# Second attention of a small language-model tower: the value products of two key blocks issued together at every second step

**Trace summary.** One profiled execution on the slowest core, in us unless ns is written; L12 is line 12 of the kernel. 1 busy time (PEld: TensorE's weight loads), 2 busy tenths in 40 slices (PEclk: granted clock), 3 DMA queues, 4 the chain that ended last, 5 costly groups with the idle time before them and its releaser, 6 DMA issues.

```text
span 1252.2 us, 14748 instructions
## 1 busy us (share of the span) xinstructions
PE 1076.8 (86%) x5540; PEld 619.6 (49%) x5540; DVE 816.2 (65%) x1192; ACT 629.4 (50%) x769; POOL 484.4 (39%) x244
## 2 busy tenths in 40 slices
PE   2557999999999999989999975998888888957998
PEld 2446545545545555445554674533333333336888
DVE  4754677787687777787766354878888887625000
ACT  2344545544555455445544314257777766835333
POOL 3130767667757766766677226140000000004200
PEclk9889999999999999999999987979999999987999
DMA  5934111111211111212111005702112111000000
GB/s 138 124 89 147 34 43 39 55 47 31 67 26 51 54 38 44 59 28 57 27 50 26 9 28 192 237 1 74 42 40 74 40 39 39 10 24 1 26 14 13
DMA packets 45314, 68.11 MB, mean 54 GB/s; under 512 B 11238, under 2 KB 32041, under 8 KB 45017
## 3 DMA queue, kind: packets, MB, share of 16 engines
q1 hardware_dynamic: 32700, 60.89, 18.3%
q10 hardware_dynamic: 12544, 6.29, 1.7%
HBM read 26.15 MB, written 20.45 MB: 37 GB/s over the span
## 4 chain that ended last, share of the span: by engine, by line
PE 65%; DVE 23%; ACT 5%; issue 3%; SPq 2%; POOL 1%; DMA 1%; ACTq 0%; DVEq 0%; POOLq 0%
PE PS L1286 13%; PE PS L1237 7%; PE PS L1445 7%; DVE MC L1047 6%; DVE MC L954 6%; PE PS L1395 6%; PE PS L1271 5%; PE PS L1205 4%; PE PS L1272 4%; PE PS L1553 4%; DVE RQ L967 3%; PE PS L1516 3%; PE PS L1340 2%; DVE WL L935 2%; PE PS L1172 1%
## 5 line engine op out<-in xcount | busy, mean ns | idle before, releaser
L577 POOL TENSOR_TENSOR PA<-PA 128x1024 f32<-128x1024 f32 x140 | 332.1, 2372 | 101.0 <-ACT PA L730 91.6
L954 DVE TENSOR_REDUCE MC<-PS 128x1 f32<-128x1024 f32 x192 | 233.4, 1216 | 134.0 <-PE PS L1237 133.3
L730 ACT ACTIVATE PA<-PS 128x1024 f32<-128x1024 f32 x192 | 196.7, 1026 | 179.8 <-PE PS L1272 179.7
L1047 DVE TENSOR_REDUCE MC<-PS 128x1 f32<-128x512 f32 x384 | 238.2, 682 | 48.9 <-PE PS L1395 48.7
L790 ACT ACTIVATE PA<-PS 128x1024 f32<-128x1024 f32 x192 | 194.4, 1024 | 62.6 <-PE PS L1431 60.8
L1286 PE MATMUL PS<-PA,V 128*64 128x512 f32 x768 | 186.2, 605 | 0.4 <-ACT DRO L712 0.3
L1395 PE MATMUL PS<-QK 64*128 64x512 f32 x384 | 142.6, 463 | 39.8 <-DVE MC L1047 27.9
L1271 PE MATMUL PS<-QK 128*128 128x512 f32 x384 | 161.0, 419 | 0.2 <-ACT QK L705 0.2
L1237 PE MATMUL PS<-QK 128*128 128x512 f32 x384 | 128.1, 415 | 37.1 <-DVE MC L954 37.1
L1272 PE MATMUL PS<-QK 128*128 128x512 f32 x384 | 152.0, 396 | 0.0
L540 POOL COPY BIG<-BIG 128x256 f32<-128x256 f32 x12 | 4.8, 400 | 352.3 <-ACT BIG L664 352.3
(11 more groups left out here) (165 smaller groups left out, 1359.1 us busy)
## 6 DMA issues: line engine op xcount, KB each, us to landing
QK<-QK SPq DMA_DIRECT2D x48, 256.0 KB, 2.9
VD<-BIG ACTq DMA_DIRECT2D x16, 384.0 KB, 3.3
V<-VD SPq DMA_DIRECT2D x12, 512.0 KB, 3.9
DRO<-RQ SPq DMA_DIRECT2D x192, 32.0 KB, 1.8
QK<-QI SPq DMA_DIRECT2D x12, 512.0 KB, 3.8
QK<-KI SPq DMA_DIRECT2D x12, 512.0 KB, 4.7
KI<-PA SPq DMA_DIRECT2D x12, 384.0 KB, 5.1
QI<-QK SPq DMA_DIRECT2D x6, 384.0 KB, 4.0
```

Source lines behind the costliest of these rows:

```text
L577: nc.gpsimd.tensor_tensor(psum_of(u), prob(g), psum_of(u), ALU.add).then_inc(psum_step, 1)
L730: nc.scalar.activation(prob(g).rearrange("p (x n) -> p x n", x=2), slot(k), ACT.Exp, scale=D1 ** -0.5)\
L954: nc.vector.tensor_reduce(MC[:, u % 2, i:i + 1], B1, AX.XY, ALU.max, negate=True).then_inc(rowmax, 1)
L1047: nc.vector.tensor_reduce(MC2[:, n % 2, i, e, hh:hh + 1], PS[:, (2 * w + e) % 3, :], AX.X, ALU.max)\
```

**Timings so far.**

| what | value |
| --- | --- |
| time, median of three runs | 1255.79 us |
| profiled execution | 1254.26 us (span of its instructions 1252.2 us) |
| mean granted TensorE clock | 0.961 |
| TensorE, VectorE, ScalarE busy, whole span | 86%, 65%, 50% |
| between 900 and 940 us of the span: TensorE, VectorE, ScalarE busy | 35.02, 34.75, 29.98 of 40.00 us, clock 1.00 |
| reductions of the second attention's maxima (L1047) | 384, 682 ns each, 48.9 us of idle time ahead of them |
| split of the maxima (L1054, L1058, L1060), once in eight steps | 0.19 + 0.21 + 0.23 us |
| value products of the second attention (L1445) | 768 instructions, 103.6 us |

**Computes.**

```python
def _attn_branch(xp, w_qkv, w_proj, b_proj, keep_heads, keep_ch):
    B2, N, C = xp.shape            # per branch: 1, 1024, 192
    hd = C // H                    # 192 / 12 = 16
    scale = hd ** (-0.5)
    qkv = (xp @ w_qkv).reshape(B2, N, 3, H, hd).transpose(2, 0, 3, 1, 4)
    ...
    a = jax.nn.softmax(jnp.einsum('bhnd,bhmd->bhnm', q, k) * scale, axis=-1)
    o = jnp.einsum('bhnm,bhmd->bhnd', a, v).transpose(0, 2, 1, 3).reshape(B2, N, C)
    o = o @ w_proj + b_proj
    ...
```

**Patch.**

`pv2` is no longer called at the end of every step for the step before. It is called at the end of every even step, for the two steps before, and after the loop for the last two. Its body, its waits and all other engines' programs are unchanged.

```diff
@@ -1486,7 +1486,8 @@
                         if w + hh < BJOBS:
                             b2_job(2 * (w + hh) + e)
                         c2_job(s_, hh, 1 - e)
-                if s_ > 0:
+                if s_ > 0 and s_ % 2 == 0:
+                    pv2(s_ - 2)
                     pv2(s_ - 1)
                 if s_ in SCALE_AT:
                     spread2(*SCALE_AT[s_])
@@ -1496,6 +1497,7 @@
                         pe.wait_ge(scaled, 2)
                     if i < 6:
                         proj2(i)
+            pv2(STEPS - 2)
             pv2(STEPS - 1)
             for t in range(6, KB):
                 proj2(t)
```

**Outcome.** New time over old: 1.0327, so slower.

The changed kernel takes 1296.63 us (median of four runs, 1295.87 to 1297.67) against 1255.6 us before: a ratio of 1.0327, with a 95% interval of 1.0309 to 1.0345. It is slower by 41 us. The profiled execution has a span of 1294.7 us, and the mean granted TensorE clock (1.00 is 2.4 GHz, 0.50 is 1.2 GHz) fell from 0.961 to 0.933.

A forecast was written before the change was run, and what follows sets the result against it. The prediction took a loop of waits between VectorE and TensorE, 2.69 us per step, as the bound; +27 for pairs, 5 back for splits and 3 more for the last steps gave +25, so 1281 us, range 1270 to 1294.

The forecast's parts named there:

- Slower, because the block is in the way: Even steps: the doubled block lasts about 1.91 us, 0.86 more, all added to VectorE's idle time; chance of slower 0.92.
- about 1.3 us of filled banks left: At the block's start, VectorE's remaining work, which already didn't quite cover the 0.98 us of value products.
- An odd step saves little, since VectorE sets its floor: Odd steps lose their value products and fall to VectorE's 2.48 us: 0.21 us saved, not 0.98.
- The sum of the order, +25 us: Whole kernel: 27 us more for pairs, some 5 back for splits, some 3 more for the last ten steps.
- 27 for the pairs: While maxima are taken, 42 pairs of steps each cost 0.86 - 0.21 = 0.65 us more: +27 us.
- the splits of the maxima: Once in eight steps, 0.63 us each, they fall into VectorE's new idle time: some 5 us back.
- the last ten steps: At the end, where ScalarE starves instead of VectorE: some 3 us more.
- The step that failed: TensorE's granted clock may be lower in the emptier odd steps and add to the loss; no size given.
- The rival forecast, 1238 us: Work queued ahead hides the longer blocks; every step runs at 2.48 us, 0.21 less over 85 steps; chance of faster 0.05.

**Why the prediction was right on the direction and wrong on the size.**

**Main cause.** The change makes the kernel 41 us slower for two reasons. About 24 us are order: sixteen value matmuls in one go keep TensorE from refilling the banks that VectorE reduces, and VectorE idles. About 16 us are clock: two steps on end have score matmuls alone, the granted clock then falls from 1.00 to 0.50, and 13 of the 47 double blocks that follow run at half speed, 3.51 us in the chain of waits instead of 1.84. With the odd steps' score matmuls issued twice, which keeps the order and brings the clock from 0.92 to 0.99 in the middle of the stage, the kernel took 1280.3 us, between 1296.6 (changed) and 1255.6 (before). With the odd steps' value products left out, so that no block was double, the clock in that stretch was still 0.93. With the same value products set apart by half a step's score matmuls, it took 1262.3 us and the clock was 0.98.

**Slower, because the block is in the way: right.** The prediction said that VectorE has about 1.3 us of filled banks left when the block starts, and that all the time added to the block becomes VectorE's idle time. The double block lasted 1.91 us, as estimated from the 0.62 and 1.05 us of four and eight matmuls, and VectorE's idle time per pair rose from 2 x 0.22 to 1.06 us, where the forecast comes to 0.22 + 0.86 = 1.08. (At the block's start the second of four reductions is ending, not beginning; the two left make the 1.3 us.)

**An odd step saves little, since VectorE sets its floor: right, slightly off in size.** The forecast floor was 2.48 us per step, a saving of 0.21. With the odd steps' value products left out altogether, an undisturbed pair took 5.07 us instead of 5.38, so an odd step saves nearer 0.3, and in the changed kernel such a pair cost 5.94 - 5.38 = 0.56 us more instead of 0.65. Without those products, 47 us of TensorE work less, the kernel gained just 5.6 us (1249.0).

**The sum of the order, +25 us: near, with misses that partly cancel.** Forecast were 27 for the pairs, 5 back for the splits of the maxima and 3 more for the last ten steps. Over eight steps, blocks at full clock are 24.93 us apart in the changed kernel (953.59 to 978.52 us of the span) and 23.18 before (933.71 to 956.89): 1.75 us more, or 18 for the 84 steps with maxima, where 22 had been forecast. The splits fall into the new gap, as forecast: a pair with a split costs 6.00 instead of 5.77 us. The ten steps behind those, from block to block, take 32.00 us instead of 27.80, 4.2 more, where 3 had been forecast. Together about 23; with the odd steps' score matmuls issued twice the kernel took 24.4 us more than the kernel before in the same series, with two blocks still slow.

**The step that failed: the clock was named and not priced.** The prediction said that a lower granted clock in the emptier odd steps would add to the loss, put nothing into the sum for it, and set the range's upper end at 1294. It cost 16 us. The price of one slow block, though not how many there would be, could be read from the trace before, where three of 96 blocks lasted 1.91 us instead of 1.05:

```profile
1018.83 0.68 PE L1395 MATMUL PS<-QK 64*128 64x512 f32 x1 [1.62 <-DVE MC L1047]
...
1019.44 1.91 PE L1445 MATMUL PS<-PA,BIG 128*17 128x512 f32 x8
...
1046.40 1.91 PE L1445 MATMUL PS<-PA,BIG 128*17 128x512 f32 x8
```

The third is the first block of the second attention, at 825.93 us of the span. The granted clock was 0.50 in these blocks; the two shown stand behind waits of TensorE of 1.62 and 0.61 us. A double block pays this twice over: 3.51 against 1.84 us in the chain, 1.67 us each, and 13 of 47 blocks did. Thirteen times 1.67 is 22; less the 3 that the three slow blocks had cost before, that is 19, an estimate. With the odd steps' score matmuls issued twice, eleven fewer blocks were slow: 18 us by the same price, of which the kernel got back 16, with the repeats' own work still in it.

**What brings the clock down.** In the changed kernel's trace the double block at 911.68 us of the span lasted 3.58 us. It follows an odd and an even step of score matmuls alone, which in the even step start 0.60 us apart, at the pace of VectorE's reductions (909.45, 910.05, 910.65). The granted clock was 0.99 from 911.20 to 911.68 us and 0.50 from there to 914.50. At ten of the 13 slow blocks it fell within 1 us of the block's start; at the other three it was at 0.50 well ahead of it. Between 840 and 1100 us of the span it was 0.92 in the changed kernel; with the odd steps' value products left out, so that the blocks are single and the stretches between them the same, 0.93; with double blocks and the odd steps' score matmuls issued twice 0.99; with the value products set apart, so that the stretch is one and a half steps, 0.98. So in these runs it is the stretch of score matmuls alone, and not the double block, that goes with the fall. The Trainium skill ("TensorE: Matmul & The Clock Gate", Loop structure matters more than you think) says that the loop nest determines whether matmuls stay at the full clock; this trace agrees, as the same instructions in another order had 0.92 instead of 0.99. Why 13 blocks were hit and the others not, the runs don't settle.

**The rival forecast, 1238 us,** in which work queued ahead hides the longer block, was wrong: what VectorE still had in filled banks covers about 1.3 us, and the block takes 1.84.

**What to carry to other kernels.**

When two engines feed each other through a few banks, compare the length of an uninterrupted block with what the banks hold: 1.84 us against 1.3 is idle time, and two blocks of 0.98 with other work between them cost 0.16 us per pair of steps instead of 0.56. Before work is bunched, look at what it leaves behind: behind a stretch paced by another engine TensorE's clock can be down (0.92 instead of 0.99 here, over 260 us), and then the bunched work is what runs at half speed. Blocks that already ran slow in the trace give the price of one; how many there will be took a run to find out.

**What was not expected of the hardware.**

- TensorE counted as busy for 234.68 of 260 us (90%) in the changed kernel, against 230.01 (88%) before, while its granted clock fell from 0.99 to 0.92. The busy share did not announce it: a score matmul counts as busy for 0.5 us even where the next starts 0.60 us later, and a slow double block counts for some 3.5 us instead of 1.9.
- Adding matmuls made the kernel faster: each score matmul of the odd steps issued twice, 1296.6 to 1280.3 us.
- A filler over all 128 rows among matmuls over 64 rows took 0.43 us to start and 0.43 to leave. Two per odd step took 0.48 us per pair of steps (6.42 instead of 5.94), and four brought the kernel to 1392.2 us.
